# Two recurrent layers and an expert layer: setup in eight banks, six of eight weight chunks copied, orders changed

## The edit

- Setup writes the eight products of q, k, v and o into eight banks one after the other; the row maxima, exponentials, sums and scalings have buffers of their own for each of q, k, v, and VectorE goes through them kind by kind.
- Six of the eight weight chunks (`CAST_J`), not four, are copied to bf16: four copies ahead of the chunks, four in each of seven chunks as before, and the last ten during the first expert tiles. A gather from a copy waits for the copies that it can need.
- The first two tiles' tokens are gathered ahead of the first weights, and their buffers zeroed earlier. TensorE transposes the first tile ahead of the barrier between the phases. The wait for the last stores, with the zeroing of six buffers, stands after VectorE's block 3 in place of ahead of the first tile; the gathers of `x1` and `s2` of tile 0 move from step 0 to step 1.
- TensorE computes the decay's blocks 5, 6 and 7 ahead of the ranks and of q; VectorE's ranks go between its first four scans and block 4.

```diff
@@ -35,8 +35,9 @@
-CAST_J = (1, 3, 5, 7)
-CASTS_IT = len(CAST_J)
+CAST_J = (1, 2, 3, 5, 6, 7)
+CASTS = (NEXP - 1) * len(CAST_J)
+CASTS_IT = 4
 RB = 5
...
@@ -338,8 +340,9 @@
-def pool_cast(nc, k, e, j):
+def pool_cast(nc, k, n):
+    e, j = 1 + n // len(CAST_J), CAST_J[n % len(CAST_J)]
     nc.gpsimd.dma_start(k.wbf[j][(e - 1) * 128:e * 128, :].rearrange("p (a b) -> p a b", b=2048),
...
@@ -352,7 +355,7 @@
     k.last_xs, k.last_tok = g.to_reg(NEXP * T - 1), g.to_reg(T - 1)
-    k.last_w, k.last_b = g.to_reg(NEXP * 128 - 1), g.to_reg((NEXP - 1) * 128 - 1)
+    k.last_w, k.last_b = g.to_reg(NEXP * 128 - 1), [g.to_reg((e + 1) * 128 - 1) for e in range(NEXP - 1)]
...
@@ -360,6 +363,10 @@
                         ).then_inc(k.w_ld[n], 16)
+    cast = 0
+    while cast < CASTS_IT:
+        pool_cast(nc, k, cast)
+        cast += 1
     for it in range(NCH):
...
@@ -367,18 +374,22 @@
                                  k.xn1b[sb][:, :].bitcast(U32), None).then_inc(k.xs_st[sb], 16)
-        if it + 1 < NEXP:
-            for i, j in enumerate(CAST_J):
-                if i == CASTS_IT // 2 and it:
-                    for st in k.s2_st:
-                        g.wait_ge(st, 16 * it)
-                pool_cast(nc, k, it + 1, j)
+        for i in range(CASTS_IT):
+            if i == CASTS_IT // 2 and 1 <= it < NCH - 1:
+                for st in k.s2_st:
+                    g.wait_ge(st, 16 * it)
+            if it < NCH - 1:
+                pool_cast(nc, k, cast)
+                cast += 1
...
     g.wait_ge(k.tab, 1)
-    if CAST_J:
-        g.wait_ge(k.cast_st, 16 * (NEXP - 1) * CASTS_IT)
+    for st in k.xs_st:
+        g.wait_ge(st, 16 * NCH)
+    g.wait_ge(k.m_zero, 2)
+    for i in range(2):
+        pool_gather(nc, k, k.xg_ld[i], k.xg[i][:, :].bitcast(U32), k.xsd[:, :], k.xidx[:, i:i + 1], k.last_xs)
     for i in range(XR):
...
@@ -389,19 +400,12 @@
     pool_weights(nc, k, 0, 4)
-    for st in k.xs_st:
-        g.wait_ge(st, 16 * NCH)
-    g.wait_ge(k.m_zero, 2)
-    for i in range(2):
-        pool_gather(nc, k, k.xg_ld[i], k.xg[i][:, :].bitcast(U32), k.xsd[:, :], k.xidx[:, i:i + 1], k.last_xs)
     k.banks.wait_full(g, ("gx", NCH - 1, FC - 1))
...
     pool_weights(nc, k, 0, 7)
-    wait_chunks(g, k)
-    g.wait_ge(k.m_zero, 2 + 2 * YR)
     for u in range(8 * NT):
...
@@ -411,8 +415,16 @@
             pool_gather(nc, k, k.xg_ld[st % 2], k.xg[st % 2][:, :].bitcast(U32), k.xsd[:, :], k.xidx[:, st + 2:st + 3], k.last_xs)
-        if r == 3 and st < NT:
+        if st == 1 and r == 0:
+            wait_chunks(g, k)
+            g.wait_ge(k.m_zero, 2 + 2 * YR)
+            pool_x1s2(nc, k, 0)
+        if r == 3 and 1 <= st < NT:
             pool_x1s2(nc, k, st)
+        if r in (3, 6) and cast < CASTS:
+            pool_cast(nc, k, cast)
+            cast += 1
         if r == 7 and st >= 2:
...
@@ -432,7 +444,9 @@
     if t and j in CAST_J:
-        pool_gather(nc, k, k.w_mld[j], k.wsl[j][:, :], k.wbf[j][:, :], k.widx[:, t:t + 1], k.last_b)
+        nc.gpsimd.wait_ge(k.cast_st, 16 * len(CAST_J) * min(t, NEXP - 1))
+        pool_gather(nc, k, k.w_mld[j], k.wsl[j][:, :], k.wbf[j][0:min(t, NEXP - 1) * 128, :], k.widx[:, t:t + 1], k.last_b[min(t, NEXP - 1) - 1])
     else:
...
@@ -460,19 +474,16 @@
     pe.wait_ge(k.small_ld, 16 * N_SMALL)
-    PT = P[6].bitcast(BF16)
     for i, n in enumerate("qkvo"):
-        if i:
-            pe.wait_ge(k.su_exp, i)
-        pe.matmul(P[0][:, :], k.su["cT" + n], k.su["basT"][:, 0:512], start=True, stop=True)
-        pe.matmul(P[1][:, :], k.su["cT" + n], k.su["basT"][:, 512:1024], start=True, stop=True).then_inc(k.su_w, 1)
-        if n != "o":
-            pe.wait_ge(k.su_norm, i + 1)
-            if i:
-                pe.wait_ge(k.su_nat, i)
-            for ic in range(FC):
-                tr = pe.transpose(PT[:, ic * 128:(ic + 1) * 128], k.wTb[:, ic * 128:(ic + 1) * 128], k.sm["idb"][:, :])
-            tr.then_inc(k.su_tr, 1)
+        pe.matmul(P[2 * i][:, :], k.su["cT" + n], k.su["basT"][:, 0:512], start=True, stop=True)
+        pe.matmul(P[2 * i + 1][:, :], k.su["cT" + n], k.su["basT"][:, 512:1024], start=True, stop=True).then_inc(k.su_w, 1)
+    for i in range(3):
+        pe.wait_ge(k.su_norm, i + 1)
+        for ic in range(FC):
+            tr = pe.transpose(P[2 * i].bitcast(BF16)[:, ic * 128:(ic + 1) * 128], k.wTb[i][:, ic * 128:(ic + 1) * 128],
+                              k.sm["idb"][:, :])
+        tr.then_inc(k.su_tr, 1)
     pe.wait_ge(k.su_end, 2)
...
@@ -729,16 +740,14 @@
         pe_tr0(nc, k, 4 * f + 3)
+    if rec:
+        pe_ga(nc, k, d, 5)
+        pe_ga(nc, k, d, 6)
+        pe_ga(nc, k, d, 7)
     if tail:
         pe_rank(nc, k, c)
-    if rec:
-        pe_ga(nc, k, d, 5)
-        pe_ga(nc, k, d, 6)
     if front:
         pe_l0_in(nc, k, f, "q", k.wnat["q"], 3)
-    if rec:
-        pe_ga(nc, k, d, 7)
-    if front:
         pe_l0_in(nc, k, f, "k", k.wnat["k"], 4)
...
@@ -755,8 +764,8 @@
+    pe_xt(nc, k, 0)
     pe.wait_ge(k.pha, 3)
-    pe_xt(nc, k, 0)
     for u in range(8 * NT + 2):
...
@@ -1092,6 +1101,10 @@
         a.wait_ge(k.silu, 2 * (t - 1))
+    else:
+        for st in k.s2_st:
+            a.wait_ge(st, 16 * NCH)
     for n in range(2):
...
@@ -1142,27 +1155,27 @@
     st.mark(v.tensor_copy(k.woutb[:, :], su["woutf"]))
-    PT = P[6].bitcast(BF16)
+    for i in range(3):
+        v.wait_ge(k.su_w, i + 1)
+        neg, mx, m2 = (cols[:, 16 + 3 * i + o:17 + 3 * i + o] for o in range(3))
+        st.mark(v.reduce_max(mx, P[2 * i][:, :], axis=AX.X))
+        st.mark(v.reduce_max(m2, P[2 * i + 1][:, :], axis=AX.X))
+        st.settle()
+        st.mark(v.tensor_tensor(mx, mx, m2, OP.max))
+        st.settle()
+        v.tensor_scalar_mul(neg, mx, -1.0).then_inc(k.su_max, 1)
+    for i in range(3):
+        v.wait_ge(k.su_max, i + 1)
+        v.wait_ge(k.su_exp, i + 1)
+        mx, m2 = (cols[:, 16 + 3 * i + o:17 + 3 * i + o] for o in (1, 2))
+        st.mark(v.reduce_sum(mx, k.wTe[i], axis=AX.X))
+        st.settle()
+        st.mark(v.reciprocal(m2, mx))
+        st.settle()
+        v.tensor_scalar_mul(k.wTb[i], k.wTe[i], m2).then_inc(k.su_norm, 1)
     for i, n in enumerate("qkv"):
-        v.wait_ge(k.su_w, i + 1)
-        if i:
-            v.wait_ge(k.su_exp, i)
-        st.mark(v.reduce_max(cols[:, 4:5], P[0][:, :], axis=AX.X))
-        st.mark(v.reduce_max(cols[:, 5:6], P[1][:, :], axis=AX.X))
-        st.settle()
-        st.mark(v.tensor_tensor(cols[:, 7:8], cols[:, 4:5], cols[:, 5:6], OP.max))
-        st.settle()
-        v.tensor_scalar_mul(cols[:, 6:7], cols[:, 7:8], -1.0).then_inc(k.su_max, 1)
-        v.wait_ge(k.su_exp, i + 1)
-        st.mark(v.reduce_sum(cols[:, 4:5], k.wTf, axis=AX.X))
-        st.settle()
-        st.mark(v.reciprocal(cols[:, 5:6], cols[:, 4:5]))
-        st.settle()
-        if i:
-            v.wait_ge(k.su_tr, i)
-        v.tensor_scalar_mul(k.wTb, k.wTf, cols[:, 5:6]).then_inc(k.su_norm, 1)
         v.wait_ge(k.su_tr, i + 1)
-        v.tensor_copy(k.wnat[n][:, :], PT[:, :]).then_inc(k.su_nat, 1)
+        v.tensor_copy(k.wnat[n][:, :], P[2 * i].bitcast(BF16)[:, :]).then_inc(k.su_nat, 1)
     v.wait_ge(k.su_nat, 3)
...
@@ -1538,6 +1551,10 @@
         dve_tables(nc, k, st)
+        for xs in k.xs_st:
+            nc.vector.wait_ge(xs, 16 * NCH)
+        for i in range(2):
+            nc.vector.memset(k.xg[i][:, :], 0.0).then_inc(k.m_zero, 1)
...
@@ -1585,11 +1602,6 @@
         dve_xg(nc, k, d, 7)
-    if c == NCH:
-        for xs in k.xs_st:
-            v.wait_ge(xs, 16 * NCH)
-        for i in range(2):
-            v.memset(k.xg[i][:, :], 0.0).then_inc(k.m_zero, 1)
...
@@ -1608,7 +1620,7 @@
         dve_tr0(nc, k, 4 * f + 3)
-    if tail:
+    if tail and not rec:
         dve_rank(nc, k, st, c)
...
@@ -1622,6 +1634,8 @@
             dve_h(nc, k, d, oc)
+        if tail:
+            dve_rank(nc, k, st, c)
         dve_b(nc, k, d, 4)
...
@@ -1643,13 +1657,10 @@
     v.drain().then_inc(k.pha, 1)
-    wait_chunks(v, k)
-    for i in range(YR):
-        v.memset(k.x1g[i][:, :], 0.0).then_inc(k.m_zero, 1)
-        v.memset(k.s2g[i][:, :], 0.0).then_inc(k.m_zero, 1)
     dve_oi(nc, k, 0)
...
     dve_oi(nc, k, 1)
+    v.wait_ge(k.pha, 3)
     for u in range(8 * NT):
...
@@ -1667,6 +1678,11 @@
                 dve_out(nc, k, st, sp - 2)
+        if u == 3:
+            wait_chunks(v, k)
+            for i in range(YR):
+                v.memset(k.x1g[i][:, :], 0.0).then_inc(k.m_zero, 1)
+                v.memset(k.s2g[i][:, :], 0.0).then_inc(k.m_zero, 1)
         if r == (3 if sp == 0 else 6) and sp + 2 < NT:
...
     dve_silu(nc, k, NT - 2)
```

More of the change, by code:

```diff
@@ L255, in tiles_a @@
     k.b1p = S("b1p", [128, 8], F32)
-    k.cols = S("cols", [128, 16], F32)
+    k.cols = S("cols", [128, 25], F32)
     k.Mst = S("Mst", [128, 128], F32)
@@ L279, in tiles_a @@
     k.wTf = k.xTf[:, :]
-    k.wTb = k.xi_bf[:, 0:1024]
+    k.wTe = [k.xT1[:, i * 2048:(i + 1) * 2048].bitcast(F32) for i in range(2)] + [k.xn1f[:, :]]
```

(17 more changed lines are left out.)

## The computation

```python
# layer 0
xn = layernorm(x)
q, k, v = (xn @ softmax(basis @ c.T, axis=0) for c in (q_coeffs, k_coeffs, v_coeffs))
M = sigmoid(decay) * M + outer(k_t, v_t)          # per token; retrieved = q_t @ M of the token before
s = retrieved @ (basis @ o_coeffs.T).T * out_scale
x = x + s * silu(L0_ffn(xn))
# layer 1
xn = layernorm(x)
u = xn @ W_in + b_in
gate_x, gate_a = sigmoid(u @ W_gx + b_gx), sigmoid(u @ W_ga + b_ga)
log_a = -8 * gate_a * softplus(a_param)
h = exp(log_a) * h + sqrt(1 - exp(2 * log_a)) * (gate_x * u)      # per token
s = h @ W_out + b_out
e = argmax(xn @ Wg + bg)                                          # one of 8 experts
g = silu(gelu(xn @ W1[e]) @ W2[e])                                # 1024 -> 4096 -> 1024
x = x + s * g
```

## Where the time went without the edit

| what | value |
|---|---|
| median of 3 runs | 2421.97 us (2417.17 to 2426.79) |
| the profiled execution, its own time | 2432.43 us |
| its span, slowest core (5) | 2431.4 us |
| spans of the eight cores | 2395.9 to 2431.4 us |
| TensorE busy | 1996.5 us (82%) |
| VectorE / ScalarE / GpSimd busy | 1021.3 / 861.5 / 555.5 us |
| TensorE's granted clock, mean by core | 0.908 to 0.932 |
| chain that ended last | PE 60%, DMA 18%, DVE 8%, issue 6%, ACT 6% |
| of it, weight gathers from float32 (`wsl<-wt`) | 16% |
| one copy `wbf<-wt`, 2048 KB written, issue to landing | 38.2 us |

### Its profile

How to read it: one execution, slowest core, us unless ns; L and a number is a source line. 1 busy time by engine, 2 the same in 40 slices (tenths; PEclk the granted TensorE clock), 3 DMA queues, 4 the chain that set the end, 5 groups by cost and what they waited for, 6 DMA issues and landing times.

```text
span 2431.4 us, 32865 instructions; the slowest of 8 cores (2395.9 to 2431.4 us)
## 1 busy us (share of the span) xinstructions
PE 1996.5 (82%) x10384; PEld 948.7 (39%) x10384; DVE 1021.3 (42%) x2002; ACT 861.5 (35%) x1295; POOL 555.5 (23%) x540
## 2 busy tenths in 40 slices
PE   2479797888788796649988889888898898988997
PEld 1144343434343342214433344444444443444443
DVE  3546566666666655512323223322232332222333
ACT  1345556757575665512211112111121121211221
POOL 0000101001010101104433234333243343333442
PEclk9768788989899998869999999999999999999999
DMA  9359877897978693971375671676817657385100
GB/s 197 77 99 138 154 130 131 133 154 132 144 132 135 109 146 78 179 144 47 92 177 155 175 191 56 172 182 155 215 58 178 191 118 202 120 198 160 47 21 3
DMA packets 89421, 323.76 MB, mean 133 GB/s; under 512 B 48358, under 2 KB 49126, under 8 KB 78248
## 3 DMA queue, kind: packets, MB, share of 16 engines
q0 software_dynamic: 70848, 268.87, 56.0%
q1 hardware_dynamic: 16704, 51.13, 6.5%
q10 hardware_dynamic: 1704, 1.65, 0.3%
HBM read 1194.58 MB, written 121.24 MB: 541 GB/s over the span
## 4 chain that ended last, share of the span: by engine, by line
PE 60%; DMA 18%; DVE 8%; issue 6%; ACT 6%; DVEq 0%; SPq 0%; ACTq 0%; POOL 0%; POOLq 0%
PE ps L768 18%; PE ps L790 17%; DMA wsl<-wt,widf 16%; PE ps L484 9%; PE ps L644 5%; PE ps L529 2%; DMA s2d<-aa 2%; PE ps L776 2%; DVE xi L1257 2%; PE ps L574 1%; PE ps L552 1%; ACT aa L904 1%; ACT aa L906 1%; ACT L137 1%; DVE bst L1181 1%
## 5 line engine op out<-in xcount | busy, mean ns | idle before, releaser
L768 PE MATMUL ps<-wsl,xgT 128*128 128x512 bf16 x2496 | 616.3, 392 | 162.3 <-DMA wsl<-wt,widf 105.2
L790 PE MATMUL ps<-wsl,hT 128*128 128x512 bf16 x2496 | 595.9, 382 | 0.0
L1079 ACT ACTIVATE hb<-ps 128x512 bf16<-128x512 f32 x312 | 186.3, 597 | 1041.1 <-PE ps L768 1034.9
L1662 DVE COPY hT<-ps 128x512 bf16<-128x512 bf16 x312 | 132.1, 423 | 866.5 <-PE ps L776 853.4
L768 PEld LDWEIGHTS ps<-wsl,xgT 128*128 128x128 bf16 x2496 | 245.8, 100 | 471.1 <-issue 204.8
L790 PEld LDWEIGHTS ps<-wsl,hT 128*128 128x128 bf16 x2496 | 233.3, 99 | 225.8 <-issue 8.3
L348 POOL DMA_INDIRECT wsl<-wt,widf x160 | 163.5, 1022 | 437.3 <-PE ps L790 332.9
L348 POOL DMA_INDIRECT wsl<-wbf,widx x152 | 150.3, 989 | 402.3 <-PE ps L790 390.9
L644 PE MATMUL ps<-w_W_out,xi_bf 128*128 128x512 bf16 x512 | 135.6, 430 | 64.8 <-DVE xi_bf L1273 64.8
L368 POOL DMA_INDIRECT xsd<-xn1b,idx x32 | 41.2, 1286 | 583.9 <-DVE idx L1407 577.4
L484 PE MATMUL ps<-xi_bf,w_W_ga 128*128 128x512 bf16 x512 | 134.6, 420 | 25.4 <-ACT aa L904 25.4
(11 more groups left out here) (201 smaller groups left out, 2252.3 us busy)
## 6 DMA issues: line engine op xcount, KB each, us to landing
wbf<-wt POOLq DMA_DIRECT2D x28, 2048.0 KB, 38.2
xr<-x SPq DMA_DIRECT2D x32, 512.0 KB, 7.0
x1d<-xr SPq DMA_DIRECT2D x32, 512.0 KB, 35.0
s2d<-cc SPq DMA_DIRECT2D x16, 512.0 KB, 16.8
s2d<-aa SPq DMA_DIRECT2D x16, 512.0 KB, 11.2
wsl<-wt,widf POOLq DMA_INDIRECT x160, 2.7
wsl<-wbf,widx POOLq DMA_INDIRECT x152
w_W_in<-W_in POOLq DMA_DIRECT2D x2, 1024.0 KB, 16.7
```

Source lines behind the costliest of these rows:

```text
L768: mm = pe.matmul(pb[:, :], k.xgT[t % 3][:, ic * 128:(ic + 1) * 128], k.wsl[j][:, ic * 512:(ic + 1) * 512], start=(ic == 0), stop=(ic == FC ...
L790: mm = pe.matmul(B.tile[4 + 2 * (jq // 4) + n][:, :], k.hT[q % 2][:, hh * 128:(hh + 1) * 128], k.wsl[jq][:, 4096 + hh * D + n * 512:4096 + ...
L1079: a.activation(k.hb[u % 2][:, :], pb[:, :], AF.Gelu).then_inc(free, 1)
L1662: v.tensor_copy(k.hT[u % 2][:, :], pb.bitcast(BF16)[:, 0:512]).then_inc(free, 1)
```

## Forecast, written ahead of the run

Four changed places, each with its own bound, were priced one by one: 17 + 14 + 20 + 65 + 15 - 15 = 116 us, from 2422 to 2306 us. The range was 2255 to 2365 us.

## Timing with the edit

The edit cost 1.8% of the run time.

The changed kernel takes 2464.27 us (median of 4 runs, 2456.78 to 2473.60) against 2421.04 us before: a ratio of 1.0178, 95% interval 1.0129 to 1.0228. It is slower by 43 us. The profiled execution took 2456.78 us; its slowest core is core 4, with a span of 2455.7 us.

A forecast was written before the change was run, and what follows sets the result against it.

The forecast's parts named there:

- Setup in eight banks: Setup: with eight banks in place of two the rounds overlap; 17 us back of the two repeated rounds' 22 us.
- The decay's blocks ahead: Recurrent chunks: blocks 5 to 7 ahead of ranks and q shorten TensorE's road to the states; 2 us a chunk, 14 us.
- The change of phase: Before the first token tile: TensorE's 32.6 us wait goes, but VectorE meets the same stores after block 3; 20 us gained.
- The three together: Setup, recurrent chunks and change of phase: the gains of 17, 14 and 20 us, all ahead of the expert phase.
- Six chunks gathered as copies in place of four: Expert phase: reads at an expert change fall from 24 MB to 20 MB, halving 130 us of TensorE waits; 65 us gained.
- 15 us of clock: Expert phase: a 9.60 us wait leaves the next block at 3.57 us instead of 1.89 us; 15 us more gained.
- The rival by which transfers cost only by the bytes written: Expert changes: transfers cost by bytes written, not read, so copied chunks save nothing; ends near 2440 us, slower given 0.03.
- the 14 waits counted: Expert phase: 14 half changes whose wait slows the next block, the count behind the 15 us gain.
- Its other half: Same rival: ten copies queue ahead of the first two changes' weights, stores still hold VectorE; near 2440 us, slower given 0.03.
- Ten copies now run beside the first expert tiles and reach into the first expert change: 15 us back: Start of the expert phase: the ten late copies run beside tiles and reach the first expert change; a 15 us loss.

## Review

### Why the prediction was wrong

The prediction said 2306 us, a gain of 116 us. Measured were 2464 us, a loss of 43 us. The main cause is the fourteen added copies of expert weights from float32 to bf16. With those fourteen left out and everything else changed, the kernel took 2292 us, 0.9491 of before; with them it takes 1.0178 of before. They cost 166 us: the ten beside the first expert tiles were priced at 15 us and cost 113 us by themselves, and the four at the start were not priced and cost 69 us by themselves.

The parts of the sum, one by one:

- **Setup in eight banks, 17 us expected.** VectorE's first work after setup moved from 58.19 to 41.45 us: 16.7 us. Right.
- **The decay's blocks ahead, 14 us expected, 2 us a chunk.** With the order alone put back a chunk took 112 us, against 110 us with it, and the expert phase began about 9 us later, so the rate was right in front. TensorE's wait for the states fell from 64.8 to 32.6 us over the run, but q shares a PSUM bank with the ranks and waits 36.4 us for VectorE's late reading of them, which the prediction did not see. At the end the two orders took the same time beside the late copies (2459 and 2464 us, intervals of the ratios 1.0125 to 1.0218 and 1.0129 to 1.0228).
- **The change of phase, 20 us expected.** The wait of 32.6 us became one of 1.2 us and, 12 us after the first expert block began, one of 17.8 us: 14 us in place of 20. The prediction had VectorE meet the last stores again behind block 3. What held TensorE was another thing, gathers that move nothing and queue behind the first tile's weights. With these taken out TensorE waited 31.8 us for VectorE, which stood at the stores and the zeroing; the two lie over each other.
- **The three together, 51 us expected.** With the copies as before and the rest changed the first expert block began at 997 to 1001 us, against 1054 to 1061 us on the four cores of before whose clock was not lowered (0.923 to 0.932). A wait of 14 to 17 us follows it, and the kernel gained 45 us.
- **Six chunks gathered as copies in place of four, 65 us and 15 us of clock expected.** With the added copies left out, six against four brought 79 us (0.9491 against 0.9816). The total is right, its parts less so: TensorE's waits for weights fell by 57 us, from 146.9 to 89.5 us, so they were not halved, and the other 22 us were not split up. The 15 us of clock were not worked out either: the 1.68 us that one first group of matmuls loses, times the 14 waits counted, is 24 us. The rival by which transfers cost only by the bytes written, so that copied chunks save nothing, fell with the 79 us. Its other half, ten copies ahead of the weights of the first changes of expert, is what happened; the prediction gave 0.03 to a slower kernel.
- **"Ten copies now run beside the first expert tiles and reach into the first expert change: 15 us back."** This step failed. With only those ten left out the kernel took 0.9711 of before: they cost 113 us. The prediction gave them no time of their own to set against the idle time of the DMA engines. A copy takes 17 to 18 us of all 16 DMA engines, ten of them 184 us. From 1100 to 1200 us, ahead of the first change of expert, the DMA engines are busy for 0.21 and 0.28 of the time without them, so some 75 us are free. The other 109 us, by this estimate, fall on changes of expert, whose own gathers held TensorE up already in the kernel before; that is near the 113 us measured. Between 1100 and 1350 us TensorE was busy for 170 us at a granted clock of 0.82 with the late copies and for 236 us at 0.99 without.
- **The four copies ahead of the chunks were not in the sum at all.** With only those four left out the kernel took 0.9893 of before: they cost 69 us. They kept the DMA engines full from 60 to 240 us (share 1.01, and 0.69 without them). The stores of layer 0's result then landed after 78.6 us, and after 25.3 us without them; the loads into the same buffers after 41.0 us, and after 5.2 us without them; and VectorE waited 61.7 us for the third chunk's tokens. Without the four copies the first expert block began at 998 to 1002 us, with them at 1056 to 1066 us.

The parts add up to the loss measured: 45 us gained by what is not copies, 79 us by six chunks in place of four, 166 us lost to the added copies, together a loss of 42 us. They must, since the three are steps of one path from the kernel before to the changed one. What tests the account is that the two groups of copies, left out one at a time, cost 69 and 113 us, 182 us against the 166 us together, within the intervals.

It was also asked whether the late copies cost because gathers that move nothing stand behind them in their queue, since TensorE waited 17.6 and 9.6 us for such gathers (and 17.8 us for one ahead of the first late copy). With those gathers of tiles 1 to 3 taken out, the kernel still took 2460 us: waits of 30.6, 21.1 and 25.0 us for real weights stood at the first changes of expert instead. So the empty gathers are not the cause. Not shown is how the cost divides between the time of the transfers, the real gathers' place behind them in one queue, and GpSimd's own wait for copies to land before it may issue a gather (41.8 us on core 4).

### What to carry to other kernels

A transfer that nothing waits for is priced like any other: how long it holds all DMA engines, times their number, set against the idle share of the DMA engines in the stretch where it is put. If that does not fit, it lands on the next stretch that waits for transfers, and at the lower TensorE clock. Look also at transfers on other queues with a buffer behind them: their latency, not their own size, is what a full queue changes.

### What the runs showed of the hardware

- A gather whose indices are all out of range is still counted at full size as HBM traffic by the profile. With 24 such gathers taken out (6 of 4.19 MB, 18 of 2.10 MB: 62.9 MB) the page's HBM reads fell by 62.9 MB, while the queue's own bytes stayed at 298.22 against 298.23 MB. The changed kernel, then the one without them:

```profile
HBM read 1093.91 MB, written 150.60 MB: 507 GB/s over the span
```

```profile
HBM read 1031.00 MB, written 150.60 MB: 480 GB/s over the span
```

So the page's GB/s of HBM cannot be read as a load here; the text goes by the busy share of the DMA engines.
- With four more copies on GpSimd's software queue, and the DMA engines full from 60 to 240 us, 512 KB transfers on SyncE's own queue landed 3.1 times as late for stores (78.6 against 25.3 us with the four copies left out) and 8 times as late for loads (41.0 against 5.2 us).
